# Softmax attention: the reciprocals of the denominators are taken on a compact copy that travels through DRAM

### What is the reference?

```python
attn = jnp.einsum('bqhd,bkhd->bhqk', q, k) * scale
attn = jnp.where(causal[None, None], attn, -jnp.inf)
attn = jax.nn.softmax(attn, axis=-1)
h = jnp.einsum('bhqk,bkhd->bqhd', attn, v).reshape(b, s, hid)
x = residual + h @ Wo.T
```

### What does the change do?

The denominators are the same on the 32 partitions of a head. The new code stores one row per head (4x512) to a DRAM scratch, loads it back as 128 partitions of 16 numbers ("columns"), inverts these 16 columns in one instruction ("invert"), stores them to a second scratch and loads that back, each row repeated over 32 partitions ("spread"). All four transfers are on SyncE's queue, in plan order with the turns and loads there; the two stores are waited for on SyncE itself. "columns" stands where "finish" stood, "invert" and "spread" one pair later, "store" one unit later than before in that pair.

```diff
             if before[1] == 0 and (p > 1 or not first):
-                behind[0].append(("finish", ended))
-                for c in range(HG - 1):
-                    behind[c + 1].append(("invert", ended, c))
+                behind[0] += [("finish", ended), ("columns", ended)]
             elif before[1] == 1 and (ended >= 0 or not first):
-                behind[0].append(("invert", ended, HG - 1))
-                behind[2].append(("store", ended))
+                behind[0] += [("invert", ended), ("spread", ended)]
+                behind[3].append(("store", ended))
...
-        plan += [("finish", NQ - 1)] + [("invert", NQ - 1, c) for c in range(HG)] + [("store", NQ - 1)]
+        plan += [(kind, NQ - 1) for kind in ("finish", "columns", "invert", "spread", "store")]
...
+                        elif item[0] == "columns":
+                            q = item[1]
+                            reach(sp, sums_out, n, NQ, q + 1, 2)
+                            reach(sp, den_spread, n, NQ, q, 16)
+                            sp.dma_start(g.den_rows, den[::D, :]).then_inc(den_stored, 16)
+                            reach(sp, den_stored, n, NQ, q + 1, 16)
+                            sp.dma_start(den_cols[:], g.den_rows.rearrange("j (p t) -> p j t", p=P)).then_inc(den_spread, 16)
+                        elif item[0] == "spread":
+                            q = item[1]
+                            reach(sp, cols_ready, n, NQ, q + 1)
+                            reach(sp, inv_ready, n, NQ, q, 16)
+                            sp.dma_start(g.inv_rows.rearrange("j (p t) -> p j t", p=P), inv_cols[:]).then_inc(rows_gathered, 16)
+                            reach(sp, rows_gathered, n, NQ, q + 1, 16)
+                            reach(sp, hT_ready, n, NQ, q)
+                            sp.dma_start(inv[:], g.inv_rows.unsqueeze(1).to_broadcast([HG, D, QB])).then_inc(inv_ready, 16)
...
-                            reach(pool, inv_ready, n, NQ, q + 1, HG)
+                            reach(pool, inv_ready, n, NQ, q + 1, 16)
...
-                            cols = slice(item[2] * P, (item[2] + 1) * P)
-                            reach(dve, hT_ready, n, NQ, q)
-                            reach(dve, sums_out, n, NQ, q + 1, 2)
-                            nc.vector.reciprocal(inv[:, cols], den[:, cols]).then_inc(inv_ready, 1)
+                            reach(dve, rows_gathered, n, NQ, q, 16)
+                            reach(dve, den_spread, n, NQ, q + 1, 16)
+                            nc.vector.reciprocal(inv_cols[:], den_cols[:]).then_inc(cols_ready, 1)
```

More of the change, by code:

```diff
@@ L98, in __init__ @@
         self.hT = scratch("hT", [E, T])
+        self.den_rows, self.inv_rows = scratch("den_rows", [HG, QB]), scratch("inv_rows", [HG, QB])
         self.x12 = scratch("x12", [T, E])
@@ L1063, in softmax_attention @@
         den = sb("den", [P, QB])
+        den_cols = sb("den_cols", [P, HG, QB // P])
+        inv_cols = sb("inv_cols", [P, HG, QB // P])
         inv = sb("inv", [P, QB])
@@ L1087, in softmax_attention @@
         sums_out = sem("sums_out")
+        den_stored = sem("den_stored")
+        den_spread = sem("den_spread")
+        cols_ready = sem("cols_ready")
+        rows_gathered = sem("rows_gathered")
         inv_ready = sem("inv_ready")
```

### Where does the old version spend its time?

One profiled execution on the slowest core, in us unless ns is written; L12 is line 12 of the kernel. 1 busy time (PEld: TensorE's weight loads), 2 busy tenths in 40 slices (PEclk: granted clock), 3 DMA queues, 4 the chain that ended last, 5 costly groups with the idle time before them and its releaser, 6 DMA issues. The chain is left out here.

```text
span 2118.2 us, 29050 instructions
## 1 busy us (share of the span) xinstructions
PE 1879.7 (89%) x10208; PEld 1288.3 (61%) x10209; DVE 1062.2 (50%) x2021; ACT 739.7 (35%) x1074; POOL 576.2 (27%) x496
## 2 busy tenths in 40 slices
PE   6999998998599998998999968689999999999970
PEld 5777775897244443443444326467878877878760
DVE  5555555421467675666767417743341443241418
ACT  3222222432015543543545543233342343241311
POOL 2310100001216654665666755600000000000015
PEclk9999999999559997999999988889999999999995
DMA  5122122454560005006000028541331341331118
GB/s 200 54 72 70 55 94 91 144 176 156 123 139 11 7 20 130 11 1 150 6 6 11 11 84 289 216 146 36 148 125 62 145 150 49 133 144 39 33 61 278
DMA packets 106702, 205.22 MB, mean 97 GB/s; under 512 B 11648, under 2 KB 45568, under 8 KB 103424
## 3 DMA queue, kind: packets, MB, share of 16 engines
q1 hardware_dynamic: 82640, 126.41, 19.8%
q0 software_dynamic: 17792, 67.11, 8.6%
q10 hardware_dynamic: 6192, 10.69, 1.4%
HBM read 135.89 MB, written 68.16 MB: 96 GB/s over the span
## 5 line engine op out<-in xcount | busy, mean ns | idle before, releaser
L1311 DVE TENSOR_REDUCE sa_piece_max<-sa_psM 128x1 f32<-128x512 f32 (+3 forms) x640 | 376.0, 604 | 214.1 <-PE sa_psM L1179 133.9
L1277 POOL TENSOR_TENSOR sa_pair_sum<-sa_probs 128x512 f32<-128x512 f32 (+1 forms) x320 | 370.1, 1168 | 281.1 <-ACT sa_probs L1251 280.2
L1251 ACT ACTIVATE sa_probs<-sa_psS 128x1024 f32<-128x1024 f32 (+1 forms) x320 | 298.6, 941 | 407.2 <-PE sa_psS L1205 236.3
L1179 PE MATMUL sa_psM<-sa_k_st,sa_q_st 96*128 96x512 f32 (+3 forms) x640 | 294.4, 473 | 47.5 <-DMA sa_q_st<-q_hi_dram 28.8
L1179 PEld LDWEIGHTS sa_psM<-sa_k_st,sa_q_st 96*128 96x128 f32 x640 | 132.0, 208 | 250.1 <-DVE sa_piece_max L1311 188.6
L1200 PE MATMUL sa_psS<-sa_q_st,sa_k_st 97*128 97x512 f32 (+1 forms) x640 | 221.5, 420 | 21.2 <-DMA sa_q_st<-sa_shift 20.6
L2034 DVE TENSOR_TENSOR ex_inner<-ex_gate,ex_psU 128x512 f32<-128x512 f32 x72 | 49.3, 686 | 247.7 <-PE ex_psU L159 247.7
L1220 PE MATMUL sa_psO<-sa_probs,sa_v 128*32 128x512 f32 (+1 forms) x1280 | 159.5, 572 | 0.3 <-ACT sa_den L1258 0.3
L1200 PEld LDWEIGHTS sa_psS<-sa_q_st,sa_k_st 97*128 97x128 f32 x640 | 123.7, 202 | 50.5 <-DMA sa_q_st<-sa_shift 16.7
L2038 DVE TENSOR_TENSOR ex_innerT_lo<-ex_psT,ex_innerT_hi 128x512 fp32r<-128x512 f32 x72 | 46.3, 684 | 170.9 <-ACT ex_innerT_hi L1970 170.9
L1879 POOL DMA_DIRECT2D raw_g<-L_ffn_WgT_in x7 | 5.3, 761 | 457.8 <-DVE ex_lo_g L2024 457.8
(11 more groups left out here) (254 smaller groups left out, 3571.8 us busy)
## 6 DMA issues: line engine op xcount, KB each, us to landing
raw_g<-L_ffn_WgT_in POOLq DMA_DIRECT2D x8, 2048.0 KB, 9.1
raw_u<-L_ffn_WuT_in POOLq DMA_DIRECT2D x8, 2048.0 KB, 9.8
raw_d<-L_ffn_WdT_in POOLq DMA_DIRECT2D x8, 2048.0 KB, 11.4
ex_x<-rows_dram SPq DMA_DIRECT2D x44, 256.0 KB, 2.6
outs_dram<-la_zeros SPq DMA_DIRECT2D x8, 1280.0 KB, 5.5
outs_dram<-ex_y ACTq DMA_DIRECT2D x36, 256.0 KB, 2.0
sa_k_st<-k_hi_dram SPq DMA_DIRECT2D x32, 256.0 KB, 10.8
sa_q_st<-q_hi_dram SPq DMA_DIRECT2D x32, 256.0 KB, 13.2
```

Of the source, the lines that this page charges most:

```text
L1179: ins = nc.tensor.matmul(bank[:, 0:width], q_st[own][j][0:R, tile * P:(tile + 1) * P], k_st[own][j][0:R, p * QB:p * QB + width], start=Tru ...
L1251: nc.scalar.activation(probs[i % 2][j][:, :, first:QB], psS[u % 2][:, :, first:QB], ACT.Exp, scale=SCALE).then_inc(probs_ready, 1)
L1277: nc.gpsimd.tensor_tensor(pair_sum[i % 2][j][:, first:QB], probs[i % 2][j][:, 0, first:QB], probs[i % 2][j][:, 1, first:QB], ALU.add).then ...
L1311: nc.vector.reduce_max(piece_max[:, j, t, p:p + 1], psM[at % 2][:, 0:width], AX_X).then_inc(max_taken, 1)
```

### How long did it take before?

| | |
|---|---|
| median of 3 runs | 2116.99 us |
| span of the profiled execution | 2118.2 us, mean granted clock 0.933 |
| softmax stage, about | 615 to 1255 us of the span |
| 1000 to 1200 us: TensorE busy | 194.74 of 200 us, granted clock 1.00 |
| 1000 to 1200 us: VectorE, ScalarE, GpSimd busy | 138.04, 100.65, 126.31 us |
| reciprocals of the change (L1329) | 64, 59.7 us in all, 940 ns each |
| bulk loads of a group issued | 962.46 to 975.34 us, and the same work near 790 to 801.7 us |

### What was predicted before the run?

The prediction took TensorE to set the pace (busy 194.74 of 200 us from 1000 to 1200 us). Its sum was 2117 - 8 + 40 + 7 = 2156, taken as 2152 us for possible overlap, range 2126 to 2172 us.

### Did it help?

Slower: a run takes 3.9% more time than it did.

The changed kernel takes 2205.97 us (median of 4 runs, 2199.6 to 2208.07), the kernel before 2119.18 us beside it: a ratio of 1.0394, with a 95% interval of 1.037 to 1.0419. The change costs about 87 us.

A forecast was written before the change was run, and what follows sets the result against it.

The forecast's parts named there:

- an overlap that did not show: Whole sum: the stall may overlap other waits, so 2152 us was taken in place of 2156 us.
- The queue behind the bulk loads: After both bulk loads inside the stage: denominators' store queues, VectorE and TensorE wait; +36 us, some 4 us for later loads.
- The end of the stage: At the stage's end: four reciprocals of 3.39 us become four transfers and a small reciprocal, some 10 us; +7 us.
- at the other block ends the transfers have a whole pair of time and should about hide: Block ends other than after bulk loads and at the stage's end: transfers about hide, no cost in the sum.
- The gain: TensorE's waits for VectorE's maxima, 9.1 us in the whole stage: about 8 us of it counted as gained.

### Why was the prediction wrong?

The prediction was 2152 us, 2126 to 2172; the kernel took 2205.97 us. The direction was right and two of its terms were. The size was off by about 54 us: 41.5 us are a cost that was called hidden and is not, 8 us a gain that did not come, and 4 us were taken off for an overlap that did not show.

**The main cause.** The change turns a reciprocal on VectorE's own data into four transfers in a row, and engines that work in order stand in front of them: VectorE for the columns when bulk loads stand ahead of them on the queue, GpSimd for the spread inverse at nearly every block end. When only the 25 bulk loads were spread out, one after each of 25 units of scores in place of one burst, the changed kernel took 2167.97 us; when only GpSimd's product was moved one pair later, 2169.29 us; with both, 2110.89 us. So the two waits are separate losses, each of which stays when only the other is taken away. The fair base for both edits is the kernel before with its loads spread out in the same way, 2091.72 us: of the 114 us that the changed kernel is behind it, the two edits take away 95 us. The other 19 us stay; the intervals place them at the end of the stage and at and after the ends of groups, where the product kept its place.

**The queue behind the bulk loads: right, in mechanism and about in size.** The prediction said that the store of the denominators would queue behind the loads, VectorE would stand at the reciprocal, and TensorE would wait about 26 us in place of 8 us, twice, for +40 us. The first store's issue took 16.38 us, TensorE's two waits were 26.5 and 25.9 us, and the two intervals in which they stand grew by 39.0 us together. The Trainium skill's page "DMA: Bandwidth & Descriptors", in "Queues, rings and completion order", says that descriptors are consumed in ring order on each SDMA engine; the trace fits that, with a store of 8 KB that was asked for at 818.46 us behind 25 loads and had landed only at 839.03 us.

**The end of the stage: about right.** +7 us were predicted, +8.3 us measured (13.9 us from the last copy to the store, against 5.5).

**The step that failed: "at the other block ends the transfers have a whole pair of time and should about hide".** For the first two transfers, which bring the columns to VectorE, it holds: VectorE waits at none of these block ends but one, where it has no maxima left to make. The other two, the store of the inverted columns and the load that spreads them, take about 8 us from the reciprocal, of which the spread alone takes 4.7 us; the prediction counted 2.4 us for each transfer. More than that, it looked for the wait only at VectorE. GpSimd reaches its product near the time of the reciprocal, waits 9.0 to 10.7 us at twelve of these thirteen ends (at most 3.1 us in the kernel before), and holds the next pair's sums behind it. TensorE then waits 0.8 to 4.2 us at twelve of them (at the ends of groups for ScalarE's copies, which wait for the product), and after nine of the thirteen it goes on for some microseconds at half the granted clock. The 13 intervals other than the two behind the bulk loads became 41.5 us longer. When GpSimd's product was put one pair later, TensorE's wait for the sums fell from 17.5 to 0.5 us, the ordinary intervals became those of the kernel before (46.7 and 63.7 us), the 13 intervals lost 37.2 of the 41.5 us, and the kernel became 37 us faster.

**The clock was left out.** At the block end that was looked at closely, after a pause of 2.0 us for pair sums the granted clock fell from 1.00 to 0.50, that is from 2.4 to 1.2 GHz, and was back at 1.00 some 9 us later; of the 4.7 us that this interval lost, less than half is the wait. TensorE's busy time rose by 21.8 us for the same matmuls. No run parts the wait from the clock: moving the product took both away. The Trainium skill's page "TensorE: Matmul & The Clock Gate", in "What's actually happening", says that the gate has these two levels and that activity releases the lower one; the trace agrees on the two levels, with 0.50 and 1.00 as its steady values.

**The gain was not there.** The prediction took 8 us off for TensorE's waits on the maxima, 9.1 us in 29 short waits. With each reciprocal of the kernel before cut from 128 to 4 columns and no transfers at all these waits were still 9.2 us, and with the small reciprocal and both edits 9.3 us; so the reciprocals did not set them. They stand where TensorE takes back one of the two buffers of the maxima from VectorE (`psM`). In the run with 4 columns VectorE was busy 41.4 us less, and the kernel gained 3.6 to 9.5 us in all, of which the trace places 2.9 us at the end of the stage; TensorE was busy for 97% of the time from 1000 to 1200 us of the kernel before.

Set right, the sum is 39.0 us after the loads, 41.5 us at the other blocks, 8.3 us at the end, 1.2 us ahead of the first new transfer and no gain: 90 us at the end of the stage, of which 88 us remain in the span.

### What carries over to other kernels?

Before a step on an engine is traded for transfers, look at every engine that waits for the result in order, not only at the one that is relieved: the price here was paid on GpSimd, by work that stood behind the wait. Small transfers that something waits for should not be put behind a burst on the same queue; with the loads spread out the kernel before alone gained 1.3% (2091.72 us). And where the busiest engine was at 97%, some 41 us of busy time saved on another bought 3.6 to 9.5 us, while a pause of 2.0 us of the busiest engine cost 4.7 us.

### What was not expected of the hardware?

After one pause the lower clock lasted long, although the engine shows as busy all the time. In the changed kernel with the bulk loads spread out, TensorE had waited 5.8 us for pair sums (start and end, length, then the busy us of PE, PEld, DVE, ACT and POOL, each with its instructions, then granted clock, DMA share, GB/s):

```profile
825.00:830.00 5.00, 2.65 (x10) 0.90 (x11) 0.00 (x0) 0.00 (x0) 5.00 (x6) 0.54 0.75 184
830.00:835.00 5.00, 5.00 (x20) 2.90 (x19) 2.74 (x5) 2.05 (x2) 2.51 (x3) 0.50 0.38 107
835.00:840.00 5.00, 5.00 (x24) 2.03 (x22) 2.61 (x5) 2.05 (x2) 1.48 (x3) 0.50 0.33 80
840.00:845.00 5.00, 5.00 (x16) 3.70 (x13) 2.98 (x6) 2.92 (x4) 2.50 (x3) 0.50 0.27 79
845.00:850.00 5.00, 5.00 (x23) 1.81 (x25) 1.91 (x4) 1.81 (x2) 2.42 (x2) 0.57 0.49 108
850.00:855.00 5.00, 4.92 (x31) 2.04 (x24) 2.55 (x5) 2.26 (x3) 1.28 (x1) 1.00 0.41 108
```

TensorE shows as busy for 5.00 of 5.00 us from 830 to 850 us (the ends of matmuls are modelled in the profile), and the clock stays at 0.50 until about 849 us; in the changed kernel, after the wait of 26.5 us, it was back some 7 us after work began. Why it stayed low so long here was not tried.

The load that spreads 8 KB over 128 partitions (each row read 32 times, 256 KB landed) took 4.7 us with nothing ahead of it on its queue, where a plain store of 256 KB lands in 2.4 us. While it landed, from 683.5 to 686.5 us, the DMA engines were busy for a share of 0.21 to 0.26; from 688.5 to 690 us, with a plain store of 256 KB, for 0.45. So some three quarters of their time went unused during the spread; whether another form of this load lands sooner was not tried. The issue of a transfer can itself be held: behind 25 bulk loads it took 16.4 and 18.2 us for two stores of 8 KB that otherwise issue in 0.52 us.
